# FFN stage of an attention-and-FFN kernel: the block scales of h kept in rows of four with a gap behind each row

## The diff under test

`h_scales` becomes a buffer of 2 x 11 x 5 elements in each partition, of which rows of four are used: element k of the 44 scales lies in row k // 4, column k % 4, and the fifth column is left empty. The helpers pass a scale tile with three dimensions through as it is. The step that writes the scales (L110), the one that reads them for the inverse (L111) and GpSimd's last multiplication (L136) therefore address 11 rows of four; `f_amax`, `f_inv` and all other tiles keep their form. Nothing else moves: no instruction is added or left out, and no wait changes.

```diff
@@ -98,13 +98,15 @@
 
 def spread(ap):
 
-    return ap.unsqueeze(2).to_broadcast([P, ap.shape[1], BLOCK16])
+    n = len(ap.shape)
+    return ap.unsqueeze(n).to_broadcast([*ap.shape, BLOCK16])
 
 
 def scale_steps(v, src, tmp):
 
     nb = src.shape[1] // BLOCK16
-    amax, scale, inv, raw = (tmp[k][:, 0:nb] for k in (0, 1, 2, 5))
+    amax, inv, raw = (tmp[k][:, 0:nb] for k in (0, 2, 5))
+    scale = tmp[1] if len(tmp[1].shape) == 3 else tmp[1][:, 0:nb]
     return [
         lambda: v.tensor_reduce(amax, blocks(src), axis=AX.X, op=ALU.max, apply_absolute_value=True),
         lambda: v.tensor_scalar(scale, amax, 1.0 / 6.0, 1e-12, ALU.mult, ALU.max),
@@ -125,7 +127,8 @@
 
 
     cols = src.shape[1]
-    scale, inv = (a[:, 0:cols // BLOCK16] for a in tmp[1:3])
+    inv = tmp[2][:, 0:cols // BLOCK16]
+    scale = tmp[1] if len(tmp[1].shape) == 3 else tmp[1][:, 0:cols // BLOCK16]
     y, m = (a[:, 0:cols] for a in tmp[3:5])
     return [
         lambda: v.tensor_tensor(blocks(y), blocks(src), spread(inv), ALU.mult),
@@ -521,7 +524,7 @@
     NG = TILES // GRP
     tmp = tuple(sb(f"f_{name}", [P, GRP * D // n], F32)
                 for name, n in (("amax", BLOCK16), ("scale", BLOCK16), ("inv", BLOCK16), ("y", 1), ("m", 1)))
-    scales = sb("h_scales", [P, 2, FF // BLOCK16], F32)
+    scales = sb("h_scales", [P, 2, FF // BLOCK16 // GRP, GRP + 1], F32)
     wp_in = sb("wp_in", [P, 2, DC * WP], F32)
     wp_hl = sb("wp_hl", [P, 2, 2, DC * WP], F32R)
     wo_in = sb("wo_in", [P, PAIRS * D], F32)
@@ -559,7 +562,7 @@
 
     def h_tmp(t):
 
-        return tmp[0], scales[:, t % 2, :], *tmp[2:], tmp[2]
+        return tmp[0], scales[:, t % 2, :, 0:GRP], *tmp[2:], tmp[2]
 
     def x_parts(t):
```

## The computation

```python
xn = _layernorm(x)                     # x: (4, 1024, 256)
x = x + attn(xn, Wq, Wkv, Wout, bout) + ffn(xn, w_gate, w_up, w_down)

def fp4_quant_dequant(x):              # blocks of 16 along the last dim
    xb = x.reshape(shape[:-1] + (shape[-1] // 16, 16))
    scale = jnp.max(jnp.abs(xb), axis=-1, keepdims=True) / 6.0
    scale = jnp.maximum(scale, 1e-12)
    idx = jnp.searchsorted(_MID, jnp.abs(xb / scale))
    q = _GRID[idx] * jnp.sign(xb / scale) * scale
    return q.reshape(shape)

def fp4_linear(x, w):
    return jnp.einsum('bsk,nk->bsn', fp4_quant_dequant(x), fp4_quant_dequant(w))

def ffn(x, w_gate, w_up, w_down):      # 256 -> 704 -> 256
    h = jax.nn.silu(fp4_linear(x, w_gate)) * fp4_linear(x, w_up)
    return fp4_linear(h, w_down)
# attn: 16 heads of 64, rotary embedding on 32 dims, softmax, output projection with bias
```

## Where the time went without the edit

| | us |
|---|---|
| median of 3 runs | 1833.71 (1833.51 to 1835.2) |
| the profiled execution's own time | 1836.2 |
| its span in the trace | 1834.4 |
| PE busy in the span | 1759.2 (96%) |
| DVE busy in the span | 1447.7 (79%) |
| POOL busy in the span | 1394.4 (76%) |
| 250 to 300 us: PE, DVE, POOL busy | 49.87, 48.10, 23.12 |

### Its profile

The page is one execution under the profiler, slowest core; times in us unless marked ns, Lnnn a source line. Parts: engine busy times, 40 slices in busy tenths (PEclk is TensorE's granted clock), DMA queues, the critical chain, the costliest instruction groups (busy, mean ns, idle before and its releaser), DMA issues.

```text
span 1834.4 us, 29198 instructions
## 1 busy us (share of the span) xinstructions
PE 1759.2 (96%) x10596; PEld 1088.1 (59%) x10596; DVE 1447.7 (79%) x2034; ACT 1066.0 (58%) x1334; POOL 1394.4 (76%) x688
## 2 busy tenths in 40 slices
PE   6979999968999999999999999999999999999899
PEld 4768999944555555555555555555555555554499
DVE  7978999978878887888788778888787878786263
ACT  4643333315666766676666666666666666767541
POOL 3863544414899899999998989999989899999810
PEclk9999999988999999999999999999999999999899
DMA  8651131121223253333234332233343323322594
GB/s 288 242 199 46 63 116 35 50 72 46 73 79 96 80 151 82 85 91 86 86 90 131 97 90 85 88 85 91 103 117 81 106 79 85 91 82 67 162 322 138
DMA packets 164591, 195.11 MB, mean 106 GB/s; under 512 B 48352, under 2 KB 112736, under 8 KB 164192
## 3 DMA queue, kind: packets, MB, share of 16 engines
q1 hardware_dynamic: 164448, 193.25, 33.9%
HBM read 133.69 MB, written 59.51 MB: 105 GB/s over the span
## 4 chain that ended last, share of the span: by engine, by line
PE 67%; DVE 19%; issue 4%; POOL 1%; DMA 1%; ACT 0%; SPq 0%; DVEq 0%; POOLq 0%; ACTq 0%
PE banks L1025 19%; PE banks L1003 17%; PE banks L945 11%; PE banks L979 9%; PE banks L1578 5%; PE banks L1008 3%; DVE half_max L1069 3%; PE banks L1034 2%; DVE h_scales L110 2%; DVE f_y L131 2%; DVE f_amax L109 2%; DVE f_y L134 2%; DVE h L583 1%; DVE q_lo L1112 1%; DVE f_inv L111 1%
## 5 line engine op out<-in xcount | busy, mean ns | idle before, releaser
L1190 POOL TENSOR_TENSOR acc<-acc,prob 128x1024 f32<-128x1024 f32 x384 | 917.8, 2390 | 80.4 <-ACT prob L1229 48.1
L1069 DVE TENSOR_REDUCE half_max<-banks 128x2 f32<-128x1024 f32 x512 | 627.1, 1226 | 218.3 <-PE banks L979 215.4
L1229 ACT ACTIVATE prob<-banks 128x1024 f32<-128x1024 f32 x512 | 509.6, 1023 | 398.4 <-PE banks L1008 390.5
L1025 PE MATMUL banks<-prob,v 128*64 128x512 f32 x2048 | 497.1, 606 | 0.0
L1241 ACT ACTIVATE banks<-max_all 128x1024 f32<-128x1024 f32 x256 | 263.4, 1029 | 15.3 <-DVE half_max L1069 3.4
L1025 PEld LDWEIGHTS banks<-prob,v 128*64 128x64 f32 x2048 | 124.6, 136 | 228.6 <-issue 190.2
L979 PE MATMUL banks<-k_hi,q_hi 64*128 64x512 f32 x1024 | 232.9, 451 | 17.9 <-DVE half_max L1069 16.3
L979 PEld LDWEIGHTS banks<-k_hi,q_hi 64*128 64x128 f32 x1024 | 96.5, 186 | 233.6 <-issue 125.9
L1190 POOL TENSOR_TENSOR acc<-prob,prob 128x1024 f32<-128x1024 f32 x64 | 153.5, 2399 | 92.7 <-ACT prob L1229 92.7
L945 PE MATMUL banks<-xT,wqk 128*128 128x512 f32 x768 | 217.3, 419 | 2.1 <-DVE k_lo L1112 2.1
L1003 PE MATMUL banks<-q_hi,k_hi 64*128 64x512 f32 x1024 | 204.4, 394 | 9.1 <-ACT prob L1229 9.1
(11 more groups left out here) (121 smaller groups left out, 2145.9 us busy)
## 6 DMA issues: line engine op xcount, KB each, us to landing
max_all<-max_scratch SPq DMA_DIRECT2D x64, 512.0 KB, 4.4
v_scratch<-v_out SPq DMA_DIRECT2D x32, 512.0 KB, 2.6
wqk<-wp_scratch SPq DMA_DIRECT2D x32, 512.0 KB, 3.8
v<-v_scratch SPq DMA_DIRECT2D x32, 512.0 KB, 5.8
inv_rows<-inv_scratch SPq DMA_DIRECT2D x128, 128.0 KB, 3.3
o_scratch<-o_norm SPq DMA_DIRECT2D x64, 256.0 KB, 2.2
o_in<-o_scratch SPq DMA_DIRECT2D x8, 2048.0 KB, 10.4
xn_scratch<-p_xT SPq DMA_DIRECT2D x32, 256.0 KB, 2.9
```

Of the source, the lines that this page charges most:

```text
L1025: ins = nc.tensor.matmul(o_ps[head * DH:(head + 1) * DH, :], v[s % 2][:, kt, at:at + DH], prob[n % SLOTS][:, head, :], start=kt == 0, stop ...
L1069: nc.vector.tensor_reduce(half_max[:, half % 2, :, t % GRP, part], guess_bank(s, i), axis=AX.X, op=ALU.max, negate=True).then_inc(half_max ...
L1190: nc.gpsimd.tensor_tensor(acc[b][:, :, :], first, prob[n % SLOTS][:, :, :], ALU.add).then_inc(added, 1)
L1229: nc.scalar.activation(prob[n % SLOTS][:, :, :], s_ps[n % 2][:, :, :], ACT.Exp).then_inc(exp_done, 1)
```

## A guess before measuring

The prediction took TensorE, back to back at 7.31 us per tile, to bound the FFN stage. Waits for h, 4.5 us, plus the last tile's 1.50 us made 6 us off, giving 1827.7 us, range 1824.0 to 1832.5.

## Timing with the edit

New time over old: 0.9959, so close to no change.

| | before | after |
|---|---|---|
| median, us | 1834.45 (1833.05 to 1836.06, 6 runs) | 1827.47 (1825.95 to 1828.74, 6 runs) |
| ratio, 95% interval | | 0.9959 (0.9947 to 0.9971) |
| span in the trace, us | 1834.4 | 1824.5 |
| VectorE writes the scales, mean of 32, ns | 1140 | 200 |
| VectorE f_inv's first step, mean, ns | 653 | 200 |

The kernel is 7.0 us faster by the medians. The change adds lines, so L110, L111, L131 and L136 of before are L112, L113, L134 and L139 of after.

The account below looks back on a forecast made before the run.

Parts of the forecast that it names:

- the steps would run at about 200 ns beside GpSimd: Writing the scales and f_inv's first step: both would run in the plain one-port way, at about 200 ns.
- the strongest way to a slower kernel: GpSimd's multiply doubled by gapped rows (1.39 to 2.8 us): loop through f_y about 7.7 us, 12 us in 32 tiles, 1846 us.
- TensorE is back to back at 7.31 us per tile: FFN stage: TensorE's gate products follow without a gap, 7.31 us apart, so nearly all VectorE saves becomes idle time.
- over 20 us: VectorE's total saving in the FFN stage's 32 tiles, nearly all of it becoming VectorE's idle time.
- The sum: Time on the path: TensorE's waits for h, 4.5 us, and its last-tile wait for hq, 1.50 us; 6 us together.
- its first term: TensorE's waits for h in the whole FFN stage, 4.5 us, counted as on the path.
- Some 0.7 us are left per tile: VectorE, each FFN tile: of 1.1 us, some 0.7 us stay saved, as VectorE must wait until GpSimd gives f_y back.
- VectorE holds TensorE up only where GpSimd splits weights: FFN stage: VectorE's chain, about 7.03 us, is longer only beside weight splits, giving 4.5 us of waits for h.
- The last tile's wait for hq: Drain of the last FFN tile: TensorE waits 1.50 us for hq; VectorE would be over 2 us earlier.

Follow-up runs that it names:

- the maxima in rows: The change, with the block maxima also in 11 gapped rows of four, so writing the scales has 11 rows on both sides; 1829.09 us, ratio 0.9968.

## Looking back

### Why the prediction was right, and where its terms were off

The main cause of the 7.0 us (1834.45 to 1827.47 us, ratio 0.9959, 0.9947 to 0.9971): two small steps of VectorE per tile, the writing of the 44 scales and the first step of their inverse, no longer stand still for GpSimd (1140 to 200 ns and 653 to 200 ns in the mean), because one side of each has 11 rows and the other 44 elements in one run. With the scales in 22 gapped rows of two, all else alike, both standstills and the whole time came back (1833.94 us, ratio 0.9996, 0.9987 to 1.0005). With 11 rows on both sides of one step, that step alone stood still again (medians 1284 and 1035 ns), though GpSimd still read the scales in gapped rows. VectorE so hands h over earlier behind the weight splits, and TensorE, which sets the time, waits 1.0 us for h in place of 4.5: the FFN stage, from the second tile's gate products to attention's first twelve in a row, took 235.34 us in place of 242.23, 6.89 less.

- **That the steps would run at about 200 ns beside GpSimd: right.** Writing the scales went from 1140 to 200 ns in the mean, the first step of f_inv from 653 to 200. The Trainium skill's page "SBUF — State Buffer", section "Who interferes with whom", says that a VectorE instruction in a two-port mode and a GpSimd instruction exclude each other, whoever issues first, while one outside the two-port modes with at most one SBUF input does not contend. The trace agrees: 1.29 us when issued 0.15 us behind GpSimd's multiply, 0.18 us when ahead of it, 0.20 us inside it once the shapes differ.
- **That GpSimd's multiply would not suffer from the gapped rows, the strongest way to a slower kernel: right.** It went from 1390 to 1401 ns.
- **That TensorE is back to back at 7.31 us per tile and turns VectorE's saving into idle time: right.** VectorE's idle time before it multiplies h by the inverses (`f_y`) went from 1.1 to 21.4 us, the "over 20 us" of the prediction, while the kernel gained 7.0.
- **The sum, 4.5 us of TensorE's waits for h and 1.5 us of its wait for hq at the last tile, was 0.9 us too small, mostly by two errors in its first term.** The 4.5 us were taken as wholly removable. 1.0 us of them stays: at the fourth tile TensorE waits for h in any case, 1.66 us before and 1.03 after. On the other side, recorded idle time understates what a wait costs: from start to start of TensorE's tiles, the 1.17 and 1.25 us waits cost 1.44 and 1.54 us, and two tiles without a recorded wait before their products, but with 4.50 in place of 4.09 us for their 24 products, cost 0.4 us each. The term measured 5.1 us in place of 4.5, the last tile's 1.7 in place of 1.5. That the forecast of 1827.7 us lies only 0.2 us from the median is partly luck: it takes 6.0 us off 1833.71, the median of three runs, and the six runs gave 1834.45, from which 7.0 us came off.
- **"Some 0.7 us are left per tile" as VectorE's saving in every tile: right in size, but misread as a property of each tile.** After the change VectorE's round through GpSimd is 6.35 us where nothing of TensorE delays it (`f_y` of 0.89 us, and 5.46 us from its end at 275.48 to the next start at 280.94), against 7.03 before. In the kernel before with GpSimd's weight splits cut from 512 and 1024 columns to 16, the writing of the scales fell from 1280 to 186 ns in the median, though nothing of it was changed. Once VectorE has caught up with TensorE, GpSimd's multiply waits for TensorE's transposes (1.1 us) and VectorE's steps come first. The standstill belongs to a lag, and what keeps the lag up in the kernel before is the tiles with a split: with them cut it was gone after ten tiles.
- **What the lag is made of.** In a tile with a split VectorE stood still twice in a row, to the end of the multiply and then to the end of the split. With only the inverse's first step freed the kernel took 1829.09 us (0.9968, 0.9956 to 0.9980), with only the writing of the scales freed 1828.88 us (0.9967, 0.9953 to 0.9981), and 5.0 and 5.5 of the 6.9 us of the stage were won. With one standstill left, the inverse's steps run beside the split, and VectorE's chain in the tile with wo's split, from the start of writing the scales to the end of `f_y`, took 4.35 us in place of 5.02 (with only the inverse's first step freed). That one step stands still again in the plain tiles costs little, as VectorE's 7.0 us stay under TensorE's 7.31.
- **That VectorE holds TensorE up only where GpSimd splits weights: nearly right.** With the splits cut and the scales as before, 6.2 of the 6.9 us were won (1828.86 us, 0.9960, 0.9946 to 0.9973). With the change on top the stage was 0.72 us shorter, of which the fourth tile's wait gives 0.63: it comes at 157 us, before the first split (159.30 us), and the prediction overlooked it.
- **The last tile's wait for hq as a term of its own: the same lag.** It also vanished with the splits cut alone. The sum stands, since it was counted once.
- **Not foreseen: the next collision.** The multiplication of h by the inverses (`f_y`), with both inputs in SBUF, rose from 909 to 1274 ns, as it now meets the splits. It cost nothing: with the splits cut it took 894 ns and the stage was as long (235.33 against 235.34 us). The same page of the Trainium skill says that a VectorE instruction with two SBUF inputs contends with a GpSimd instruction that reads SBUF; the trace agrees (1.90 us beside a split of a pair of attention weights, 0.89 elsewhere).

The profiled execution after is 9.9 us shorter in span than that of before, 3 us more than the medians and the stage give. Most of this is which executions were profiled: that of before took 1836.2 us, 1.75 above its kernel's median, that of after 1826.29 us, 1.18 below. In the traces the surplus lies behind the stage, in attention, which the change does not touch: from attention's twelve products to the end of the span it is 1448.9 us before and 1445.7 after, and 1445.5 to 1446.8 in the five other kernels, and TensorE waited 9.1 us for the exponentials of ScalarE (`prob`) there in place of 6.5. What stays open is why attention differs by that much between executions.

### What to carry to other kernels

A VectorE instruction of 44 elements that takes 1.1 us and ends together with a GpSimd instruction is a collision, not a cost; giving its source and destination outer counts that are neither both even nor equal took it away for 15 to 23 ns and one unused column. Before counting such a standstill times the number of tiles, compare the engine's period with that of the engine that sets the pace: here 7.0 against 7.31 us made most of it free, and apart from the first tiles only those with two standstills in a row cost time. Read the price of a wait from start to start of the bounding engine's work, as the recorded idle time misses part of it.

### What was not expected of the hardware

- The same instruction, with the same operands, was 186 ns or 1280 ns in the median according to whether VectorE ran ahead of or behind GpSimd by some tenths of a microsecond (258.89 us, ahead of GpSimd's 259.16, with the splits cut, or 264.65, behind 264.50, without): being held makes VectorE late for the next multiply too, and this ended after ten tiles only because its 7.0 us per tile are below TensorE's 7.31.
- 11 rows of four on both sides are held (174 ns at best, 1284 in the median), 11 against 44 are not (200), 22 rows of two against 44 are (180, 1293): the counts of rows on the two sides decide, not the gap.
- The reciprocal of 44 elements, with source and destination in SBUF, took 428 ns in the mean in both kernels and at most 430 ns. It ran beside GpSimd's multiply after the change (280.08 us) and, with the maxima in rows too, beside wo's split (0.43 us at 233.69): it was never held.
